# Mixture layers: routing in two batches of two units, and the experts' coefficients spread over rows by DMA

## The edit

The units are routed in two batches of two. The second batch's transposes, logits and routing are placed between the experts' groups of the first. GpSimd normalises the second batch's chunks. The transposed coefficients are kept as float32 on 16 rows; instead of matmuls with a selection matrix, one DMA per group spreads the rows of its experts over the 128 rows of a buffer in SBUF, with two such buffers that units take in turn. The shared group, which has no coefficient, comes first in every unit. There are two accumulator banks, ten matmuls on constants ahead of the first transpose, unrolled loops, and in mixture 1 a store per unit. The core of the diff (the new functions keep the arithmetic of the old ones on slices of chunks):

```diff
-    PGate, PUp, PCo, PAcc, PM = bank[0:2], bank[2:4], bank[4:6], bank[6], bank[7]
-    (s_var, s_rstd, s_xn, s_mod, s_xT, s_hT, s_lgw, s_mix, s_down, s_lg, s_ex, s_co, s_cow, s_coT, s_chain) = (
-        sem(n) for n in "var rstd xn mod xT hT lgw mix down lg ex co cow coT chain".split())
-    gate_w, gate_r = [sem("gate_w0"), sem("gate_w1")], [sem("gate_r0"), sem("gate_r1")]
-    up_w, up_r = [sem("up_w0"), sem("up_w1")], [sem("up_r0"), sem("up_r1")]
-    co_w, co_r = [sem("co_w0"), sem("co_w1")], [sem("co_r0"), sem("co_r1")]
-    acc_r = sem("acc_r")
+    PGate, PUp, PX, PAcc, PM = bank[0:2], bank[2:4], bank[4], bank[5:7], bank[7]
     G, R = mo.groups, mo.routed
-    BUFS = 3
-    turns = [(G + 1) // 2, G // 2]
-    cturns = [(R + 1) // 2, R // 2]
+    ORDER = (R, *range(R))
+    BUFS, WARM = 3, 10
+    HALF = CHUNKS // 2
+    BATCHES = (slice(0, HALF), slice(HALF, CHUNKS))
+    s_var, s_rstd, s_xn, s_mod, s_lg, s_ex, s_oh, s_cT, s_mix, s_down, s_chain = (
+        sem(n) for n in "var rstd xn mod lg ex oh cT mix down chain".split())
+    xt_w, xt_r, pm_w, pm_r, acc_r = (sem(n) for n in "xt_w xt_r pm_w pm_r acc_r".split())
+    gate_w, gate_r, up_w, up_r = (sem(n) for n in "gate_w gate_r up_w up_r".split())
+    s_cb = [[sem(f"cb{p}_{h}") for h in range(2)] for p in range(2)]
+    s_add = sem("add")
...
-    cop = sb(f"{tag}_cop", [P, CHUNKS, P], BF16)
-    coT = sb(f"{tag}_coT", [P, UNITS, UNIT], BF16)
+    cT = sb(f"{tag}_cT", [EXPERTS, UNITS, UNIT])
+    cb = [sb(f"{tag}_cb{p}", [P, R, UNIT]) for p in range(2)]
     sg = [sb(f"{tag}_sg{i}", [P, UNIT]) for i in range(2)]
     it = [sb(f"{tag}_it{i}", [P, UNIT]) for i in range(BUFS)]
     res = sb(f"{tag}_res", [P, UC, DM])
-    COVERS = (slice(0, UC), slice(UC, CHUNKS))
-    turned = (*PGate, *PUp)
+    TURN_M = {key: i for i, key in enumerate((("L", 0), ("C", 0), ("C", 1), ("L", 1), ("C", 2), ("C", 3)))}
     block = ctx.enter_context(nc.Block())
 
     @block.sync
     def _(sp):
-        for free in (*gate_r, *up_r, *co_r, acc_r):
-            sp.sem_inc(free, FREE)
-        sp.sem_inc(s_down, BUFS)
+        def spread(u):
+
+            sp.wait_ge(s_cT, u + 1)
+            if u >= 2:
+                sp.wait_ge(s_mix, (u - 1) * G)
+            for j in range(R):
+                src = cT[mo.per * j:mo.per * (j + 1), u, None, :].to_broadcast([mo.per, mo.f, UNIT])
+                sp.dma_start(cb[u % 2][:, j, :], src).then_inc(s_cb[u % 2][2 * j // R], 16)
+
+        def store(u):
+
+            sp.wait_ge(s_add, u + 1)
+            sp.dma_start(out.rearrange("b (i p) d -> p (b i) d", p=P)[:, u * UC:(u + 1) * UC, :],
+                         shared.x_tok[:, u * UC:(u + 1) * UC, :]).then_inc(shared.s_out, 16)
+
+        for u in range(UNITS):
+            spread(u)
+            if out is not None and u >= 2:
+                store(u - 2)
+        if out is not None:
+            store(UNITS - 2)
+            store(UNITS - 1)
+            sp.wait_ge(shared.s_out, 16 * UNITS)
 
     @block.gpsimd
     def _(g):
-        nc.gpsimd.memset(cop[:].bitcast(F32), 0.0).then_inc(s_co, 1)
-        for k, own in enumerate(COVERS):
+        for k, own in enumerate(BATCHES):
             g.wait_ge(s_var, k + 1)
             nc.gpsimd.tensor_tensor(rstd[:, own], var[:, own], shared.mhalf[:, own], ALU.pow).then_inc(s_rstd, 1)
+        g.wait_ge(s_rstd, 2)
+        for c in range(HALF, CHUNKS):
+            ins = nc.gpsimd.tensor_scalar(xn[:, c, :], shared.x_tok[:, c, :], bna[:, c, 0:1], rstd[:, c:c + 1],
+                                          ALU.subtract, ALU.mult)
+            if c % UC == UC - 1:
+                ins.then_inc(s_xn, 1)
         if pr is not None:
             pr.start_gpsimd(g)
...
+        def coefficients(u):
+
+            pe.wait_ge(s_oh, u // 2 + 1)
+            need(pe, pm_r, TURN_M["C", u])
+            for c in range(UC):
+                ins = pe.transpose(PM[0:EXPERTS, c * P:(c + 1) * P], oh[0][:, u * UC + c, :], shared.ident[:])
+            ins.then_inc(pm_w, 1)
+
...
-        def coefficients(u, g):
-            b = g % 2
-            pe.wait_ge(co_r[b], u * cturns[b] + g // 2 + FREE)
-            pe.matmul(PCo[b][:], mo.sel[:, g, :], coT[:, u, :], start=True, stop=True).then_inc(co_w[b], 1)
-
...
+        for k in range(WARM):
+            pe.matmul(PAcc[k % 2][:, 0:P], shared.ident[:], shared.ident[:], start=True, stop=True)
+        turned(0)
+        turned(1)
+        logits(0)
+        logits(1)
+        gate_up(0)
+        gate_up(1)
+        for k in range(UNITS * G):
+            if k == 0:
+                coefficients(0)
+            elif k in (1, 2):
+                turned(k + 1)
+            if k >= 1:
+                down(k - 1)
+                gate_up(k + 1)
+            if k == 1:
+                coefficients(1)
+            elif k in (3, 4):
+                logits(k - 1)
+            elif k in (8, 9):
+                coefficients(k - 6)
+            i = k - (UNITS - 1) * G
+            if i >= 0 and pr is not None:
+                if i == 0:
+                    pe.wait_ge(pm_r, len(TURN_M))
+                pr.start_tensor(pe, PM, i)
+        down(UNITS * G - 1)
...
+        def turned_coefficients(u):
+
+            act.wait_ge(pm_w, TURN_M["C", u] + 1)
+            nc.scalar.activation(cT[:, u, :], PM[0:EXPERTS, :], ACT.Identity).then_inc(pm_r, 1)
+            act.wait_ge(pm_r, TURN_M["C", u] + 1)
+            act.sem_inc(s_cT, 1)
+
...
+        def route(k):
+
+            own = BATCHES[k]
+            n = own.stop - own.start
+            v.wait_ge(pm_w, TURN_M["L", k] + 1)
+            link(V.tensor_copy(lg[:, own, :].rearrange("p c e -> p (c e)"), PM[:, 0:n * EXPERTS]))
+            v.sem_inc(pm_r, 1)
+            for c in range(own.start, own.stop):
+                ins = V.max(top[:, c, :], lg[:, c, :])
+            link(ins)
+            V.tensor_tensor(ex[:, own, EXPERTS], top[:, own, 1], top[:, own, 0], ALU.subtract)
+            V.tensor_tensor(ex[:, own, 0:EXPERTS], lg[:, own, :], top[:, own, 0:1].to_broadcast([P, n, EXPERTS]),
+                            ALU.subtract).then_inc(s_lg, 1)
+
...
+        def mix(k):
+
+            u, g, b, t = k // G, ORDER[k % G], k % 2, it[k % BUFS]
+            v.wait_ge(up_w, k + 1)
+            v.wait_ge(gate_r, k + 1)
+            need(v, s_down, k - BUFS + 1)
+            V.tensor_tensor(t[:], sg[b][:], PUp[b][:], ALU.mult).then_inc(up_r, 1)
+            v.wait_ge(up_r, k + 1)
+            if g == R:
+                v.sem_inc(s_mix, 1)
+            else:
+                v.wait_ge(s_cb[u % 2][2 * g // R], 16 * R // 2 * (u // 2 + 1))
+                V.tensor_tensor(t[:], t[:], cb[u % 2][:, g, :], ALU.mult).then_inc(s_mix, 1)
+
...
-                link(V.tensor_tensor(t[:], t[:], PCo[b][:], ALU.mult))
-                v.sem_inc(co_r[b], 1)
...
+        stats(BATCHES[0])
+        V.tensor_scalar(shift[:, 0, :], mo.mod[:, 4, :], 1.0, None, ALU.add)
+        V.tensor_scalar(shift[:, 1, :], mo.mod[:, 3, :], 0.0, None, ALU.add).then_inc(s_mod, 1)
+        v.wait_ge(s_rstd, 1)
+        for c in range(HALF):
             ins = V.tensor_scalar(xn[:, c, :], shared.x_tok[:, c, :], bna[:, c, 0:1], rstd[:, c:c + 1],
                                   ALU.subtract, ALU.mult)
             if c % UC == UC - 1:
                 ins.then_inc(s_xn, 1)
-
+        stats(BATCHES[1])
         v.wait_ge(shared.s_w2, 16 * shared.late)
...
-        v.wait_ge(s_co, 1)
-        split3(V, link, [cop[:, :, k * EXPERTS:(k + 1) * EXPERTS] for k in range(PARTS)],
-               oh[0][:], oh[1][:]).then_inc(s_co, 1)
-        for k in range(2):
-            v.wait_ge(s_cow, k + 1)
-            V.tensor_copy(coT[:, 2 * k:2 * k + 2, :].rearrange("p u t -> p (u t)"),
-                          PCo[k][:].bitcast(BF16)).then_inc(s_coT, 1)
-        ch.end()
...
+        route(0)
+        places(0)
+        weights(0)
+        for k in range(UNITS * G):
+            mix(k)
+            u, i = k // G, k % G
+            if i == 0 and u >= 1:
+                add(u - 1)
+            if k == 4:
+                route(1)
+            elif k == 5:
+                places(1)
+            elif k == 6:
+                weights(1)
+            if u == UNITS - 1 and pr is not None:
+                pr.start_vector(v, PM, i)
+        add(UNITS - 1)
...
-def store(nc, ctx, shared, out):
-    s_out = ctx.enter_context(nc.semaphore("s_store"))
-    block = ctx.enter_context(nc.Block())
-
-    @block.sync
-    def _(sp):
-        sp.dma_start(out.rearrange("b (i p) d -> p (b i) d", p=P), shared.x_tok[:]).then_inc(s_out, 16)
-        sp.wait_ge(s_out, 16)
```

More of the change, by code:

```diff
@@ L54, in program @@
             with ExitStack() as ctx:
-                mixture(nc, ctx, bank, shared, shared.moe0, "f0", True, pr)
+                mixture(nc, ctx, bank, shared, shared.moe0, "f0", pr=pr)
             with ExitStack() as ctx:
@@ L58, in program @@
         with ExitStack() as ctx:
-            mixture(nc, ctx, bank, shared, shared.moe1, "f1", False)
```

(237 more changed lines are left out.)

## The computation

```python
# mixture 0 (16 experts of width 64, one shared expert of width 128)
router_probs = softmax(x_flat @ router_w)
topk_probs, topk_idx = top_k(router_probs, 2)
coeff = einsum('tk,tke->te', topk_probs, one_hot(topk_idx, 16))
for g, u, d, c in zip(gate_w, up_w, down_w, coeff.T):
    acc += (silu(x_flat @ g) * (x_flat @ u)) @ d * c[:, None]
out = acc + (silu(x @ shared_gate_w) * (x @ shared_up_w)) @ shared_down_w
# mixture 1: the same with width 32, two shared experts of width 64 each,
# and the two weights divided by (their sum + 1e-9)
x = x + gb * out
```

## The kernel as it stood

| what | before |
|---|---|
| median of 3 runs | 1012.93 us (1010.77 to 1021.53) |
| the profiled execution: time, span | 1012.57 us, 1010.9 us |
| TensorE matmul busy | 795.7 us (79%) |
| VectorE busy | 689.5 us (68%) |
| ScalarE busy | 462.3 us (46%) |
| GpSimd busy | 260.3 us (26%) |
| DMA: bytes moved, mean rate | 9.30 MB, 9 GB/s |

### Profiler output for the unedited kernel

How to read it: one execution, slowest core, us unless ns; L and a number is a source line. 1 busy time by engine, 2 the same in 40 slices (tenths; PEclk the granted TensorE clock), 3 DMA queues, 4 the chain that set the end, 5 groups by cost and what they waited for, 6 DMA issues and landing times. The chain is left out here.

```text
span 1010.9 us, 17671 instructions
## 1 busy us (share of the span) xinstructions
PE 795.7 (79%) x6019; PEld 511.1 (51%) x6093; DVE 689.5 (68%) x1779; ACT 462.3 (46%) x783; POOL 260.3 (26%) x234
## 2 busy tenths in 40 slices
PE   2577888777877788877897537999978989886697
PEld 2463555445554455544654334555544555555454
DVE  2768978777788877888787666555455665744554
ACT  2256465654666645665566111222325655552221
POOL 1323534432244223432334260000430202001000
PEclk7688999989999899899998757999969999996799
DMA  5500000000000000000000000000000000000001
GB/s 164 119 2 1 1 2 1 2 1 2 1 2 1 1 3 2 1 1 1 2 1 2 1 0 1 0 0 0 1 1 2 2 1 3 1 2 1 0 1 41
DMA packets 21773, 9.30 MB, mean 9 GB/s; under 512 B 13197, under 2 KB 20906, under 8 KB 21690
## 3 DMA queue, kind: packets, MB, share of 16 engines
q1 hardware_dynamic: 19178, 7.41, 2.9%
q10 hardware_dynamic: 2512, 0.79, 0.3%
HBM read 7.15 MB, written 1.05 MB: 8 GB/s over the span
## 5 line engine op out<-in xcount | busy, mean ns | idle before, releaser
L1064 DVE TENSOR_TENSOR eb<-eb,Gs 128x512 f32<-128x512 f32 x128 | 92.6, 725 | 44.7 <-ACT eb L827 23.1
L1922 DVE TENSOR_REDUCE mx<-bank 128x2 f32<-128x512 f32 x128 | 83.8, 687 | 56.6 <-PE bank L1782 56.6
L505 PE MATMUL bank<-hnT,wi 128*128 128x512 f32 x192 | 107.5, 659 | 10.4 <-DVE cv L1036 9.1
L1036 DVE SCALAR_TENSOR_TENSOR cv<-bank,pla,cv 128x510 f32<-128x510 f32 x144 | 107.0, 744 | 3.4
L611 PE MATMUL bank<-eb,dtx 128*32 128x128 f32 x1024 | 56.9, 296 | 60.6 <-DVE eb L1064 60.4
L827 ACT ACTIVATE eb<-bank 128x512 f32<-128x512 f32 x128 | 74.8, 599 | 57.3 <-PE bank L599 48.6
L1782 PE MATMUL bank<-km,q 32*128 32x256 f32 x512 | 77.6, 419 | 21.0 <-ACT Pt L1875 14.0
L1875 ACT ACTIVATE Pt<-bank 128x512 f32<-128x512 f32 x128 | 69.5, 595 | 52.8 <-PE bank L1796 52.7
L1408 ACT ACTIVATE f_sg<-bank 128x512 f32<-128x512 f32 x56 | 33.3, 598 | 130.0 <-PE bank L1330 129.9
L1483 DVE TENSOR_TENSOR f_it<-f_sg,bank 128x512 f32<-128x512 f32 x56 | 38.5, 687 | 74.1 <-PE bank L1330 59.6
L611 PEld LDWEIGHTS bank<-eb,dtx 128*32 128x32 f32 x1024 | 20.6, 110 | 133.3 <-DVE eb L1064 101.7
(11 more groups left out here) (241 smaller groups left out, 1684.2 us busy)
## 6 DMA issues: line engine op xcount, KB each, us to landing
wi_all<-in_W_in SPq DMA_DIRECT2D x1, 1164.0 KB, 10.8
x_tok<-in_x SPq DMA_DIRECT2D x4, 256.0 KB, 14.1
out_x<-x_tok SPq DMA_DIRECT2D x1, 1024.0 KB, 4.5
wo_all<-in_W_out SPq DMA_DIRECT2D x1, 512.0 KB, 9.2
moe_gate<-in_gate SPq DMA_DIRECT2D x1, 512.0 KB
moe_up<-in_up SPq DMA_DIRECT2D x1, 512.0 KB
moe_down<-in_down SPq DMA_DIRECT2D x1, 512.0 KB
wi_all<-in_W_in SPq DMA_DIRECT2D x1, 388.0 KB, 5.6
```

The source lines that it names most:

```text
L505: pe.matmul(bk[:], wi[:, off:off + P], hnT[:], start=True, stop=True).then_inc(w, 1)
L1036: ins = V.scalar_tensor_tensor(acc[:, :, s:], src[:, :, :SEQ - s], pla[:, j:j + 1], acc[:, :, s:], ALU.mult, ALU.add)
L1064: V.tensor_tensor(eb[q][:], eb[q][:], Gs[p][:, c, None, :].to_broadcast([P, 4, CHUNK]), ALU.mult).then_inc(s_M, 1)
L1922: V.tensor_reduce(mx[s][:, :, col], PN[H % NB][:].rearrange("p (c t) -> p c t", c=2), AX.X, ALU.max).then_inc(n_r[H % NB], 1)
```

## Expected

TensorE bounds the expert stage before the change; afterwards the spreading DMAs bind mixture 0. From 1013 us, plus 92 in mixture 0 and minus 10 in mixture 1, it forecast 1095 us, 8 times in 10 between 978 and 1290.

## Measured

Change in run time: +22.5%.

| what | before | after |
|---|---|---|
| median, runs beside each other | 1014.37 us (4 runs) | 1245.84 us (4 runs, 1236.48 to 1248.02) |
| ratio | 1 | 1.225, 95% interval 1.217 to 1.233 |
| span of the profiled execution | 1010.9 us | 1234.8 us |
| mixture 0, first statistics to last addition | 149.1 us | 334.1 us |
| mixture 1, first statistics to the end | 93.7 us | 134.8 us |

The kernel is 231 us slower. In the two profiles the mixtures account for all of it: 185.0 us more in mixture 0 (584.89 to 733.98 us of the span before, 582.24 to 916.34 us after) and 41.1 us more in mixture 1, against 223.9 us between the spans.

A forecast was written before the change was run, and what follows sets the result against it.

The forecast's parts named there:

- That the spreading would bind: Mixture 0: spreading DMAs take 205 us against 101 us of expert work, so mixture 0 lasts 92 us more.
- two engines would carry a transfer of mixture 0: Transfers are divided by their source rows, so two engines carry the 8.4 MB of mixture 0.
- The rate of those engines: Spreading in mixture 0: 20.5 GB/s per busy engine, 41 GB/s for two, so 205 us.
- the prediction's own sum for mixture 0: Mixture 0 lasts 20 + 205 + 8 = 233 us instead of about 36 + 101 + 4 = 141.
- the shared path as a worse form: Neighbouring source rows share one path, little above one engine's rate: mixture 0 up to 410 us, mixture 1 205; chance 0.25.
- Mixture 1: With four engines and 13 us per unit, mixture 1 stays close to its compute and saves some 10 us.
- The gain of the rest: Coefficient matmuls, routing wait and final store shrink: some 40 us less in all without a new limit.
- The coefficient matmul of 0.38 us: Expert groups: 48 coefficient matmuls of 0.38 us go, 18 us in both mixtures.
- The routing ahead of the first multiplication: Wait for the first expert: halved routing saves about 15 us in mixture 0 and 8 us in mixture 1.
- The way to the other side: All 16 engines work on each transfer, 2.1 MB land within a unit's compute, and the time is 980 us.

## Afterwards

### Why the prediction was wrong in size and right in direction

**The main cause.** The coefficients lie on rows 0 to 15 of SBUF, and a DMA reads the two or four rows of one group of experts, over and over, to fill 128 rows. The rows are read in groups of four (0 to 3, 4 to 7, and so on), and all reading of one such group together gets about 27 GB/s. In mixture 0 both engines of a transfer read the same group of four, so its 8.4 MB took 303 us, 27.7 GB/s, against roughly 100 us of expert work. Three runs changed only the source rows. That gives the coefficients to other experts than their own, and leaves the bytes and the rows that are written as they are. With each transfer reading rows of different groups, the kernel took 1058.85 us instead of 1245.84. The other two kept this in mixture 1 and changed the pairs in mixture 0: with two neighbours of different groups the kernel took 1063.36 us, with two rows of one group that are not neighbours 1201.09 us. That the spreading carries the whole loss is shown by leaving it out, and the coefficients with it: 976.42 us, under the 1015.13 us of the kernel before.

**That the spreading would bind, and that two engines would carry a transfer of mixture 0.** Right. The DMA share was 0.12 in mixture 0 and 0.24 in mixture 1, two and four of 16 engines, as many as a transfer has source rows. The Trainium skill, DMA: Bandwidth & Descriptors, section "Why a DMA increments its semaphore by 16 and not by 1", says that the number of engines is the largest up to 16 that divides the slowest dimension on both sides; this trace agrees. So does the run with one DMA per expert, where the slowest dimension was 64 or 32 copies: a share of 0.88.

**The rate of those engines: the step that failed.** The prediction took 20.5 GB/s per busy engine from the first slice of the profile before, hence 41 GB/s for two engines and 205 us for the bytes of mixture 0. Measured were 27.7 GB/s for both together and 303 us. With 303 us in its place, the prediction's own sum for mixture 0 comes out: 20 + 303 + 8 = 331 us, against 334.1 measured. So the path that it added up was right, and the term for the spreading was mis-sized.

The 20.5 was not an engine's rate. The slice has a busy share of 0.55, not 0.5, which makes 18.6 GB/s per busy engine, and the next slice, with more engines busy, gives 12.4. Windows of the profile before, in the order start and end, length, busy us of PE, PEld, DVE, ACT and POOL, granted clock, DMA share, GB/s:
```profile
0.00:25.27 25.27, 7.30 (x45) 7.14 (x45) 7.06 (x41) 5.43 (x16) 4.94 (x16) 0.77 0.55 164
25.27:50.54 25.27, 14.68 (x53) 10.30 (x54) 20.11 (x53) 7.25 (x12) 10.08 (x14) 0.64 0.60 119
```
Nor was it a limit: with source rows in two groups the same two engines moved 50 GB/s. Scaling a rate by the number of engines says nothing when they all read one place. With one DMA per expert, as much as fourteen engines were busy and moved 27 to 34 GB/s in mixture 0, and the kernel took 1211.2 us.

The prediction had the shared path as a worse form, with a chance of 0.25 and a price of 410 us, too high by a third. Its range reached 1245.84 us for the sake of that form, not of the sum; by the form's own price mixture 0 alone would have made 1013 + 20 + 410 + 8 - 141 = 1310 us, beyond the range.

The Trainium skill, SBUF — State Buffer, section "Door 1: The DMA port swizzle", says that four neighbouring partitions share a DMA port and gives a measured 27.6 GB/s for partitions 0 to 3. The 27 GB/s here agree, and so do the two runs with pairs of rows: 26 GB/s inside such a group and 50 across two.

**Mixture 1.** It was to stay near its compute and save some 10 us; it became 41.1 us longer. Four engines, which begin with rows 0 to 3, gave 25 to 29 GB/s in the first 15 us, from 1120 to 1135 us of the span, not 82, and VectorE waited 53.0 us in all. With four rows of four groups that wait was 6.9 us. Later the rate rose to between 59 and 74 GB/s with as many engines busy; why was not tested.

**The gain of the rest.** It was put at some 40 us; with the spreading left out the kernel was 38.7 us under the one before. The sum was right, and partly by luck, for its parts were not. The coefficient matmul of 0.38 us freed only 0.21 us per group (2.82 to 2.61 us), some 10 us in all instead of 18. The routing ahead of the first multiplication shrank by 20.5 us in mixture 0 (35.7 to 15.2), not 15, and by 13.4 us in mixture 1, not 8: from 28.7 us (917.16 to 945.84 us of the span before) to 15.3 (1099.97 to 1115.29 us after). The working given for the 15 does not yield it either: half of the stretch from 601.28 to 620.57 us is 9.6. Together the measured parts are more than 38.7 us, so some us were lost again elsewhere in the mixtures; where was not separated.

**A second price of the waits.** TensorE's granted clock is 0.50 (1.2 GHz) from 605 to 640 us, where it does nothing. The eight down matmuls after the wait take 2.08 us at 0.50, and the eight from 647.01 us on take 1.05 us at 1.00 (2.4 GHz). Over the kernel a gate matmul took 717 ns on average, before 629. The gate, up and down matmuls of both mixtures are busy 207.0 us instead of 183.4, 23.6 us more; how much of that lengthens the kernel was not separated.

**The way to the other side.** The prediction gave 980 us if all 16 engines work on each transfer, for then it would land in time. With one DMA per expert 16 engines could, and a share of 0.88 says that they did; the kernel still took 1211.2 us. The condition was the wrong one.

### What to carry to other kernels

Before a DMA spreads a few SBUF rows over many, count the bytes that each group of four source rows must give, and set them against the compute that they must hide behind. In mixture 0 a unit needs 2.1 MB in some 25 us of compute, 84 GB/s. One group of rows gave 27 GB/s whatever the number of engines, and two groups gave 50, so neither can keep up. Rows that are read together should lie in different groups: that brought 187 us here. It still left the kernel 4% above the one before, where a matmul of 0.38 us did the same spreading. Four engines on four groups moved 102 GB/s in mixture 1; whether mixture 0 could be spread that way was not tried.

### What the runs showed of the hardware that was not expected

- Reads of SBUF rows 0 to 15 by DMA are limited by groups of four rows: 26 to 27 GB/s for pairs inside a group (0 and 1, 0 and 2, and so on), 50 GB/s for pairs across two (3 and 4, 0 and 8, and so on), all with two engines busy.
- The busy share of the DMA engines does not show the work done: 0.12 moved 27 GB/s, 0.88 moved 32 GB/s, 0.13 moved 50 GB/s.
- A single engine reached 25 GB/s from SBUF to SBUF in packets of 2 KB (50 GB/s on two, 102 on four, each engine on a group of its own). Whether the engines or the groups set that 25 was not separated.
